# Order of the products in a down and an output tile: all of 512 columns, then all of 256 columns

### What does this kernel compute?

```python
def ffn(x):            # W1, W3: 1024 x 256, W2: 256 x 1024
    hidden = silu(einsum('bsd,hd->bsh', x, W1)) * einsum('bsd,hd->bsh', x, W3)
    return einsum('bsh,dh->bsd', fwht(hidden), W2)

def attn(x):           # expand: 1088 x 256, project: 256 x 512
    query, key, linear, pre_gelu = split(einsum('bsd,ed->bse', layernorm(x) * gamma + beta, expand))
    geglu = linear * gelu(pre_gelu)
    local, value = geglu[..., :256], geglu[..., 256:]
    a = softmax(query @ key.T * scale + causal_mask_and_slope) @ value
    return x + einsum('bse,de->bsd', concatenate([local, a]), project)

x = x + 0.5 * ffn(layernorm(x))
x = x + attn(x)
x = x + 0.5 * ffn(layernorm(x))
```

### What was edited?

Within a tile, all products with the high stationary half (512 columns) come first, then all with the low half (256 columns). In a down tile with i = 0, the first row waits for `gate_hi` of each chunk and the second for `gate_lo`; before, both products stood behind `gate_lo`. The waits for `w2_lo` in the very first down tile stay ahead of the wide products. In an output tile, the waits for `pt_lo` and `vw_lo` now stand behind the wide products of the local part alone.

```diff
-            def wide(out, stationary, moving, start, stop):
-
-                mm(out, stationary(0), moving.rearrange("p h d -> p (h d)"), start, False)
-                return mm(out[:, 0:D], stationary(1), moving[:, 0], False, stop)
+            def both_halves(split):
+
+                return split.rearrange("p h d -> p (h d)")
...
                 if kind == "down":
                     t = slice(i * P, (i + 1) * P)
+                    slots = [gate_slot(("up", f, b, c)) for c in range(NC)]
                     for c in range(NC):
                         if (f, b, i) == (0, 0, 0) and c % 2 == 0:
                             pe.wait_ge(w2_lo, c // 2 + 1)
                         if i == 0:
+                            pe.wait_ge(gate_hi, GATES[("up", f, b, c)] + 1)
+                        mm(acc_bank(s), hidden(slots[c], 0)[:, t], both_halves(W2[:, c]), c == 0, False)
+                    for c in range(NC):
+                        if i == 0:
                             pe.wait_ge(gate_lo, GATES[("up", f, b, c)] + 1)
-                        slot = gate_slot(("up", f, b, c))
-                        ins = wide(acc_bank(s), lambda h: hidden(slot, h)[:, t], W2[:, c], c == 0, c == NC - 1)
+                        ins = mm(acc_bank(s)[:, 0:D], hidden(slots[c], 1)[:, t], W2[:, c, 0], False, c == NC - 1)
                     ins.then_inc(acc_full, 1)
...
                     for e in range(KD):
-                        wide(acc_bank(s), lambda h: HID[:, cat_slot(b, e), h, t], WP[:, e], e == 0, False)
+                        mm(acc_bank(s), HID[:, cat_slot(b, e), 0, t], both_halves(WP[:, e]), e == 0, False)
                     pe.wait_ge(pt_lo, SOFT[("pt", 0, b, i)] + 1)
                     pe.wait_ge(vw_lo, NT * b + i + 1)
                     for j in range(i + 1):
-                        ins = wide(acc_bank(s), lambda h: PT[:, h, j, t], VW[:, b, j], False, j == i)
+                        mm(acc_bank(s), PT[:, 0, j, t], both_halves(VW[:, b, j]), False, False)
+                    for e in range(KD):
+                        mm(acc_bank(s)[:, 0:D], HID[:, cat_slot(b, e), 1, t], WP[:, e, 0], False, False)
+                    for j in range(i + 1):
+                        ins = mm(acc_bank(s)[:, 0:D], PT[:, 1, j, t], VW[:, b, j, 0], False, j == i)
                     ins.then_inc(acc_full, 1)
```

### What did one profiled run look like?

One profiled execution on the slowest core, in us unless ns is written; L12 is line 12 of the kernel. 1 busy time (PEld: TensorE's weight loads), 2 busy tenths in 40 slices (PEclk: granted clock), 3 DMA queues, 4 the chain that ended last, 5 costly groups with the idle time before them and its releaser, 6 DMA issues.

```text
span 200.9 us, 2880 instructions
## 1 busy us (share of the span) xinstructions
PE 194.3 (97%) x989; PEld 160.8 (80%) x989; DVE 136.5 (68%) x321; ACT 96.4 (48%) x189; POOL 50.0 (25%) x57
## 2 busy tenths in 40 slices
PE   7899999999999999999999999999999999999993
PEld 2598888788888888888877887888888888888882
DVE  3749777977869967899689897583763532355531
ACT  2377554769417762668763757312553101443200
POOL 4269695000469910397000200001000000000000
PEclk9999999999999999999999999999999999999999
DMA  5990000090000020000200000000000011000011
GB/s 161 364 302 24 0 2 0 0 340 4 0 0 0 3 52 0 0 3 3 52 0 0 3 2 0 0 3 2 0 0 0 3 52 52 0 0 3 0 52 52
DMA packets 4798, 7.72 MB, mean 38 GB/s; under 512 B 816, under 2 KB 3248, under 8 KB 4528
## 3 DMA queue, kind: packets, MB, share of 16 engines
q1 hardware_dynamic: 4352, 7.15, 10.8%
q10 hardware_dynamic: 432, 0.39, 0.6%
HBM read 5.97 MB, written 1.05 MB: 35 GB/s over the span
## 4 chain that ended last, share of the span: by engine, by line
PE 77%; DVE 11%; POOL 6%; DMA 2%; ACT 2%; issue 1%; SPq 0%; DVEq 0%
PE ring L971 44%; PE acc L971 31%; POOL w_raw L484 2%; DMA raw<-w_in 2%; POOL w_raw L482 2%; PE acc L1004 2%; DVE residual L862 1%; DVE normed L727 1%; DVE w_raw L683 1%; DVE residual L860 1%; DVE hidden_T L796 1%; DVE gated L790 1%; DVE bn L742 1%; DVE raw L842 1%; DVE probs_T L902 1%
## 5 line engine op out<-in xcount | busy, mean ns | idle before, releaser
L971 PE MATMUL ring<-normed_T,w_split 128*128 128x512 f32 (+1 forms) x408 | 90.6, 379 | 0.9 <-DVE normed_T L820 0.6
L971 PEld LDWEIGHTS ring<-normed_T,w_split 128*128 128x128 f32 x408 | 72.6, 188 | 15.5 <-DVE normed_T L820 1.1
L554 ACT ACTIVATE gated<-ring 128x512 f32<-128x512 f32 x40 | 23.8, 598 | 52.7 <-PE ring L971 51.3
L971 PE MATMUL acc<-w_split,hidden_T 128*128 128x512 f32 x240 | 44.9, 340 | 0.0
L790 DVE TENSOR_TENSOR gated<-gated,ring 128x512 f32<-128x512 f32 x34 | 23.2, 686 | 27.7 <-PE ring L971 27.4
L971 PEld LDWEIGHTS acc<-w_split,hidden_T 128*128 128x128 f32 x240 | 37.1, 188 | 6.0 <-DVE w_split L896 0.4
L796 DVE TENSOR_TENSOR hidden_T<-gated,hidden_T 128x512 fp32r<-128x512 f32 x32 | 22.7, 709 | 2.2 <-ACT hidden_T L561 1.8
L561 ACT ACTIVATE hidden_T<-gated 128x512 fp32r<-128x512 f32 x32 | 20.1, 628 | 6.2 <-DVE gated L790 5.7
L971 PE MATMUL ring<-normed_T,expand_split 128*128 128x512 f32 x96 | 22.9, 393 | 0.0
L860 DVE TENSOR_TENSOR residual<-residual,acc 128x256 f32<-128x256 f32 x24 | 10.0, 415 | 17.2 <-PE acc L971 17.2
L971 PEld LDWEIGHTS ring<-normed_T,expand_split 128*128 128x128 f32 x96 | 17.7, 188 | 3.7
(11 more groups left out here) (86 smaller groups left out, 187.8 us busy)
## 6 DMA issues: line engine op xcount, KB each, us to landing
raw<-w_in SPq DMA_DIRECT2D x7, 256.0 KB, 4.9
w_raw<-expand_in SPq DMA_DIRECT2D x1, 1152.0 KB, 5.2
w_raw<-w_in SPq DMA_DIRECT2D x1, 1024.0 KB, 7.4
out<-residual SPq DMA_DIRECT2D x8, 128.0 KB, 1.7
residual<-x_in SPq DMA_DIRECT2D x6, 128.0 KB, 6.7
w_raw<-proj_in SPq DMA_DIRECT2D x1, 512.0 KB, 6.1
normed<-normed SPq DMA_DIRECT2D x4, 128.0 KB, 2.2
residual<-x_in ACTq DMA_DIRECT2D x2, 128.0 KB, 2.8
```

The costliest lines, as they stand in the source:

```text
L554: nc.scalar.activation(gated[:, n % GATE_BUFS], ring_bank(s), ACT.Silu if s[0] == "up" else ACT.Gelu).then_inc(act_ready, 1)
L971: return nc.tensor.matmul(out, stationary, moving, start=start, stop=stop)
```

### How long did it take before?

| What | Value |
|---|---|
| Median of 3 runs (lowest, highest) | 202.59 us (202.47, 202.61) |
| The profiled execution's own time | 202.58 us |
| Its span in the trace | 200.9 us |
| Mean granted TensorE clock, share of full speed | 0.998 |
| PE (TensorE products) busy | 194.3 us, 97% |
| PEld (TensorE weight loads) busy | 160.8 us, 80% |
| DVE (VectorE) busy | 136.5 us, 68% |
| ACT (ScalarE) busy | 96.4 us, 48% |

### What was expected?

The prediction took TensorE to bound the kernel where the change acts. Two waits, +0.7 and +0.1 us, less 0.6 us from faster pace, gave +0.2 us: 202.7 us, range 202.0 to 203.6.

### Faster or slower?

The kernel needs nearly the same time, 0.2% more.

The kernel takes 202.91 us (202.69 to 204.32, 21 runs) against 202.56 us (202.37 to 203.02, 21 runs): ratio 1.002, 95% interval 1.0011 to 1.003. It is slower by 0.35 us of the medians, 0.17%. The profiled execution took 202.84 us, with a span of 201.1 us (before: 202.58 and 200.9) and a mean granted clock of 0.997.

What follows compares the result with a forecast made beforehand.

Steps and rivals of the forecast that it cites:

- within 0.2%: Outcome case for the whole kernel: its time stays within 0.2% of the kernel before; chance 0.45.
- slower by over 0.2%: Outcome case for the whole kernel: it becomes slower than the kernel before by over 0.2%; chance 0.33.
- The main cause, the first down tile: Very first down tile: more products left behind the fourth low half of W2, 1.42 us instead of 0.71; loses 0.7 us.
- The pace of grouped products: Down and output tiles: a grouped pair costs 349 ns instead of 353 ns, 4 ns less.
- The other side that had been named: Alternation costs TensorE more; groups run at 225 and 115 ns, 146 pairs give back 1.9 us: 201.5 us. Faster: chance 0.22.
- How much of that gain arrives: Down and output tiles: 146 of 164 pairs give back about 0.6 us, leaving out 18 in the first output tiles.
- the chain that the prediction called all TensorE: Behind the very first down tile until 101.88 us: the chain is all TensorE, so the 0.7 us loss stays.
- The wait in the last block: Last block's first down tile: wide products reach the seventh chunk while ScalarE writes its high half; 0.1 us more.

### Why was the prediction right, and which terms were off?

The prediction was 202.7 us, +0.2 us against before, with one loss of 0.7 us, one of 0.1 us and a gain of 0.6 us. The change took 202.91 us, +0.35 us (ratio 1.002, interval 1.0011 to 1.003), so the time lay in the range and on the slower side. The prediction gave chances of 0.45 to "within 0.2%" and 0.33 to "slower by over 0.2%"; the medians are 0.17% apart, and the interval of the ratio, 0.11% to 0.30%, holds the border between the two, so the runs do not decide between them.

The main cause is the very first down tile: the new order leaves six more products of 256 columns behind a wait for VectorE, and the tile takes 0.71 us longer. About 0.4 us of small gains elsewhere pay for part of it.

**The main cause, the first down tile: right, mechanism and size.** TensorE stands there for the last low half of W2. In the old order two of eight pairs were left behind that wait, in the new one two products of 512 columns and all eight of 256. Forecast 0.7 us; the tile took 3.31 us before and 4.02 us after, +0.71 us. With the old order put back in that tile alone, the kernel went from 202.91 to 202.37 us and the tile to 3.32 us. With the new order in that tile alone, the kernel before went from 202.58 to 203.28 us (ratio 1.0042, interval 1.0029 to 1.0055) and the tile to 4.03 us. With that tile grouped as six and two chunks, so that two pairs are left behind the wait, it took 3.32 us and the kernel 202.21 us. So the cause is shown: it is the work that the order moves behind the wait, and neither the additional waits nor the grouping.

**The pace of grouped products: right where the old pace was 353 ns a pair.** The forecast was 4 ns a pair, from rows of 229 ns and 120 ns against 353 ns for an alternating pair. In the last block a tile of eight pairs went from 2.83 to 2.79 us, 5 ns a pair. The other side that had been named, a gain of 1.9 us from still faster rows, did not come.

**How much of that gain arrives: mis-sized.** The sum counted 146 pairs as if each gave its 4 ns to the end, 0.6 us. Gains reached the end in the three tiles behind the first (0.10 us), the four output tiles of the second sequence (0.07 us), four down tiles of the last block (0.14 us) and the very last three down tiles (0.11 us). That is 0.42 us, from 98 pairs. The four down tiles in the attention gave nothing. Two of them stand ahead of a score product whose load comes 0.12 us after VectorE's masked rows in either kernel. These rows did not move with the two tiles, so 0.07 us ended as waiting; the chain that the prediction called all TensorE hides this wait among TensorE's pieces. The other two took 2.78 us each in the old order already, and 2.80 and 2.77 us in the new one: the prediction had read the old pace, 2.83 us, from the last block and taken it for all tiles. Why these two were faster in the old order was not isolated.

**The wait in the last block: right in kind, about twice the size.** 0.1 us was forecast, beside the gain of pace, for the products that now reach the last chunk before ScalarE has written its high half. The tile took 2.98 us instead of 2.86 us to the next tile's start (3 x 0.229 us ahead of 190.21; 3 x 0.353 us ahead of 190.24), 0.12 us more although its own gain of pace is in it. With the products by twos (one run), where no load stands for ScalarE, the same tile took 2.78 us, so the wait costs 0.20 us. The prediction timed the last wide product, which would come 7 x 0.229 us behind the tile's start at 186.54, at 188.14 us, when ScalarE is all but done (188.16 us). What stands for ScalarE is the weight load of that product, which comes earlier: the load engine stood idle from 188.22 - 0.35 = 187.87 us.

The terms measured in the trace are +0.71 + 0.04 + 0.01 - 0.10 - 0.07 - 0.14 = +0.45 us. (The second and third are the attention's tiles and the last four tiles, wait and gain together.) The stretches between differ by -0.07 us; their order is unchanged but for the first sequence's output tiles, which lie where the chain runs over VectorE and gave 0.01 us at most. Together they are the +0.38 us between the same two points of the traces, beside +0.35 us of the medians.

### What carries over to other kernels?

Where an engine waits in the middle of a tile for its last operand, the price of an order is the work that it leaves behind that wait, and one such tile can cost more than all others gain. Sort a tile for pace only up to its last late operand: the same grouping as six and two in the first tile turned a loss of 0.2% into a gain of 0.15% (interval 0.06% to 0.24%). When adding up small gains over a chain, drop those ahead of a product that waits for another engine in both kernels, and read the old pace in each stretch, not in one tile for all.

### What did the runs show of the hardware?

At the full granted clock (2.4 GHz), products in rows of one width took 229 ns (512 columns) and 120 ns (256 columns). In the down tiles of the last block a pair of them took 353 ns where the widths alternate one by one (2.83 us a tile), and 348 to 349 ns where they go by twos or by eights (2.78 to 2.79 us). Alternation alone is not what costs the 4 to 5 ns: two down tiles among the score tiles, each behind a score product (from 75.82 and from 79.00 us before the change), alternate one by one and took 2.78 us, 348 ns a pair. What sets the one pace or the other stays open.

The Trainium skill, page "TensorE: Matmul & The Clock Gate", section "Back-to-back issue gap", gives a gap of N / 2.4 + 2.5 ns for a single product at the warm clock; as an estimate worked out from that page, this is 216 + 109 = 325 ns a pair in any order. The traces, with 348 to 353 ns, are 23 to 28 ns above it and show two paces for the same work, which the formula lacks. The same section says that products of 512 columns go at about 131 ns in a sustained stream; the 229 ns of these traces disagree, and the measurement decides.
